# One convolution stage of a perceiver kernel: bias, output product and ternary-weight passes placed at other points of the stage

**Profiler page.** One profiled execution on the slowest core, in us unless ns is written; L12 is line 12 of the kernel. 1 busy time (PEld: TensorE's weight loads), 2 busy tenths in 40 slices (PEclk: granted clock), 3 DMA queues, 4 the chain that ended last, 5 costly groups with the idle time before them and its releaser, 6 DMA issues. The chain is left out here.

```text
span 1735.3 us, 23885 instructions
## 1 busy us (share of the span) xinstructions
PE 1564.1 (90%) x8246; PEld 908.9 (52%) x8248; DVE 1316.5 (76%) x3128; ACT 1156.9 (67%) x2168; POOL 255.2 (15%) x264
## 2 busy tenths in 40 slices
PE   6799999999999699999999999969774879788798
PEld 5466666666666244444444444445461745544676
DVE  3477777777777699999999999967886485496532
ACT  3466666666666599999999999928673324575431
POOL 3332332332330100000000000031001410410000
PEclk9899999999999699999999999979986959889998
DMA  5532432433432555555555555172001540550320
GB/s 161 154 140 103 146 139 105 146 136 108 146 132 87 139 130 124 134 126 122 128 123 134 127 122 127 50 247 103 2 1 55 121 105 1 133 125 1 121 97 25
DMA packets 103550, 192.01 MB, mean 111 GB/s; under 512 B 9093, under 2 KB 13221, under 8 KB 102918
## 3 DMA queue, kind: packets, MB, share of 16 engines
q1 hardware_dynamic: 103430, 190.49, 38.2%
HBM read 123.12 MB, written 51.42 MB: 101 GB/s over the span
## 5 line engine op out<-in xcount | busy, mean ns | idle before, releaser
L526 ACT ACTIVATE mix_probs<-l0x_bank 128x512 f32<-128x512 f32 x1024 | 509.2, 629 | 26.5 <-PE l0x_bank L587 26.5
L371 DVE CUSTOM_DVE_ANT_0 cm_above<-l0x_bank,cm_above 128x256 f32<-128x256 f32 x1024 | 372.8, 420 | 127.0 <-ACT cm_above L318 126.5
L560 DVE TENSOR_TENSOR mix_psums<-mix_psums,mix_probs 128x2048 f32<-128x2048 f32 x192 | 440.1, 2292 | 21.0 <-ACT mix_probs L526 1.2
L318 ACT ACTIVATE cm_above<-l0x_bank 128x512 f32<-128x512 f32 x512 | 280.1, 601 | 126.3 <-PE l0x_bank L403 125.9
L587 PE MATMUL l0x_bank<-l0x_qs,mix_ks 98*128 98x512 f32 x1024 | 282.4, 418 | 8.8 <-DMA l0x_qs<-mix_nm 8.6
L587 PEld LDWEIGHTS l0x_bank<-l0x_qs,mix_ks 98*128 98x128 f32 x1024 | 183.8, 189 | 174.1 <-ACT mix_probs L526 82.4
L606 PE MATMUL l0x_bank<-mix_probs,mix_v 128*32 128x512 f32 x2048 | 247.0, 600 | 0.0
L41 PE MATMUL l0x_bank<-cm_wv,cm_ctx 128*128 128x512 f32 x768 | 214.3, 414 | 0.0
L41 PE MATMUL l0x_bank<-cm_ctx,cm_wk 128*128 128x512 f32 x768 | 210.5, 411 | 1.4 <-DVE prep_q_lo L272 1.4
L41 PEld LDWEIGHTS l0x_bank<-cm_wv,cm_ctx 128*128 128x128 f32 x768 | 135.5, 189 | 54.8 <-issue 31.4
L41 PEld LDWEIGHTS l0x_bank<-cm_ctx,cm_wk 128*128 128x128 f32 x768 | 134.8, 188 | 54.5 <-issue 31.1
(11 more groups left out here) (349 smaller groups left out, 1793.8 us busy)
## 6 DMA issues: line engine op xcount, KB each, us to landing
mix_ks<-ctx_keys SPq DMA_DIRECT2D x192, 256.0 KB, 4.2
ctx_keys<-cm_k_cut SPq DMA_DIRECT2D x32, 1024.0 KB, 4.3
cm_ctx_raw<-ctxT SPq DMA_DIRECT2D x32, 512.0 KB, 6.5
ctx_values<-cm_v SPq DMA_DIRECT2D x16, 1024.0 KB, 5.3
mix_v<-ctx_values SPq DMA_DIRECT2D x64, 256.0 KB, 2.6
w_raw<-L_ffn_w SPq DMA_DIRECT2D x8, 1024.0 KB, 10.4
gu_raw<-L_ffn_w_gate SPq DMA_DIRECT2D x3, 1024.0 KB, 5.2
gu_raw<-L_ffn_w_up SPq DMA_DIRECT2D x3, 1024.0 KB, 5.2
```

The costliest lines, as they stand in the source:

```text
L318: nc.scalar.activation(above[n % MX_SLOTS][:], bank[:, b:b + 2, HALF:], ACT.Relu).then_inc(max_cut, 1)
L371: nc.vector.tensor_tensor_reduce(out=rest, in0=bank[:, b + j, 0:HALF], in1=rest, scale=1.0, scalar=-FAR, op0=ALU.add, op1=ALU.max, accum_o ...
L526: nc.scalar.activation(probs[n % NPROBS][:, j, t, :], bank[:, i % RING, :], ACT.Exp, scale=SCALE).then_inc(ring_read, 1)
L560: nc.vector.tensor_tensor(total[:], total[:], p[:, :, t, :], ALU.add).then_inc(tile_added, 1)
```

**Timings so far.**

| what | value |
| --- | --- |
| time, median of 3 runs | 1737.26 us (1737.1 to 1737.98) |
| time of the profiled execution | 1737.1 us |
| span of its trace | 1735.3 us |
| TensorE matmul busy | 1564.1 us (90%) |
| VectorE busy | 1316.5 us (76%) |
| ScalarE busy | 1156.9 us (67%) |
| GpSimd busy | 255.2 us (15%) |

**Task.**

```python
# dynamic convolution, added to the residual x (its input is the layer norm of x)
x_proj = x @ W_in.T + b_in                     # 512 x 512
for h in range(8):                             # 64 features each, taps KS = 3,3,7,7,11,11,21,21
    c = x_h @ Wc[h]                            # rank R = 4
    dyn = einsum('bnr,rk,rd->bnkd', c, A[h, :, :k], V[h])
    K_hat = alpha * dyn + (1 - alpha) * base[h, :k]
    o_h = einsum('bnkd,bnkd->bnd', K_hat, windows(x_h, k))
y = concat(o_h) @ W_out.T + b_out

# feed-forward: weights w1 (2048 x 512) and w2 (512 x 2048) are made ternary
def weight_quant(w):
    scale = 1.0 / clip(mean(abs(w)), 1e-05)
    return clip(round(w * scale), -1, 1) / scale
```

**Modification.**

- b_out is loaded to all 128 partitions, and GpSimd adds it to the four tiles of x once the norm has read them; the four matmuls that put it into the PSUM banks are gone.
- The product with W_out is done for all four tiles of `acc` after the loop, 48 matmuls in one sequence, into the four banks of `ps_a`, and starts when the last `ys` has been copied.
- ScalarE rounds and cuts all four pieces of w1 before its first copy of the loop. The magnitudes of w2 are taken in rounds 1 to 4, and w2 is rounded in rounds 11 to 14.
- The mean of w2 is totalled behind round 8 into a PSUM bank of its own, and VectorE takes it at round 9.
- The 42 static taps are put in another order: 28 before the loop and 14 in it, one in each of rounds 0 to 13.

```diff
--- before.py
+++ after.py
@@ -800,7 +800,7 @@
 
 HC, HR = 8, 8 * RANK
 UNDER_W2 = HT * D
-W2_MEAN = 13
+W2_MEAN, W2_ROUND = 8, 11
 DC = D // HC
 
 
@@ -830,7 +830,7 @@
         self.raw = s.sb("raw", [P, KT, D], F32)
         self.w = [w_in, [s.sb(f"w1{i}", [P, KT, D], F32R) for i in range(2)]]
         self.b_in = s.sb("b_in", [P, KT], F32)
-        self.b_out = s.sb("b_out", [1, D], F32)
+        self.b_out = s.sb("b_out", [P, D], F32)
         self.alpha = s.sb("alpha", [P, KT], F32)
         self.alpha2 = s.sb("alpha2", [2, KT], F32)
         self.sig = s.sb("sig", [P, 3, KT], F32)
@@ -887,7 +887,7 @@
         sp.wait_ge(taps_in, 64)
         sp.dma_start(scratch, padded[:]).then_inc(taps_out, 16)
         sp.dma_start(b_in[:], I["L0_attn_b_in"]).then_inc(small_in, 16)
-        sp.dma_start(b_out[:], I["L0_attn_b_out"].rearrange("(o d) -> o d", o=1)).then_inc(small_in, 16)
+        sp.dma_start(b_out[:], along_rows(I["L0_attn_b_out"])).then_inc(small_in, 16)
         sp.dma_start(base[:], I["L0_attn_base"]).then_inc(small_in, 16)
         sp.wait_ge(taps_out, 16)
 
@@ -981,14 +981,14 @@
         block, done = keep["block"], keep["done"]
 
 
+        beside = KT * RANK - 2
         EARLY_TAPS = [[(0, 0), (0, 1)], [(0, 2), (1, 0)], [(1, 1), (1, 2)], []]
-        FIRST_TAPS = [(1, tap) for tap in range(3, TAPS[1])] + [(2, tap) for tap in range(TAPS[2])]
-        widest = [(KT - 1, tap) for tap in range(TAPS[KT - 1])]
-
-        BESIDE = [widest[i + (i + 1) // 2:][:2 - i % 2] for i in range(KT * RANK)]
-        ADDED = [sum(map(len, EARLY_TAPS)) + len(FIRST_TAPS) + i + 1 + sum(map(len, BESIDE[:i])) for i in range(KT * RANK)]
-        assert sum(BESIDE, []) == widest and sum(BESIDE[:KT * RANK - 2], []) == widest
-        outs = [ps_a[:, 2, :], ps_a[:, 3, :], ps_b[:, 2, :], ps_b[:, 3, :]]
+        begun = [tap for taps in EARLY_TAPS for tap in taps]
+        rest = [(t, tap) for tap in range(MAXTAPS) for t in range(KT) if tap < TAPS[t] and (t, tap) not in begun]
+        rest.sort(key=lambda at: at[0] == KT - 1)
+        FIRST_TAPS, LATER_TAPS = rest[:-beside], rest[-beside:]
+        BEFORE = len(begun) + len(FIRST_TAPS)
+        assert all(t == KT - 1 for t, tap in LATER_TAPS)
 
         def window(t, tap):
             at0 = EDGE - TAPS[t] // 2 + tap
@@ -1000,6 +1000,14 @@
             sp.wait_ge(outer, KT)
             for i in range(w2.PIECES):
                 w2.load(sp, I["L0_ffn_w2"], i)
+
+        @block.gpsimd
+        def _(pool):
+
+            pool.wait_ge(normed_n, NORM_ALL)
+            pool.wait_ge(c.small_in, 48)
+            for t in range(KT):
+                nc.gpsimd.tensor_tensor(x[:, t, :], x[:, t, :], b_out[:], ALU.add).then_inc(added, 1)
 
         @block.scalar
         def _(act):
@@ -1025,24 +1033,19 @@
             for t in range(KT):
                 act.wait_ge(flipped, t + 1)
                 nc.scalar.copy(xflip[:, t, :], ps_a[:, t, :]).then_inc(xflip_n, 1)
-            def weights(n):
-
-                if n in (0, 1, 3, 5):
-                    w1.round(act, (n + 1) // 2)
-                elif n < 2 * w1.PIECES:
-                    w1.cut(act, n // 2 - 1 if n < 7 else w1.PIECES - 1)
-                else:
-                    if n == 2 * w1.PIECES:
-                        act.wait_ge(w1.cut_n, w1.PIECES)
-                    w2.magnitudes(act, n - 2 * w1.PIECES, c.aside[:])
+            for i in range(w1.PIECES + 1):
+                if i < w1.PIECES:
+                    w1.round(act, i)
+                if i >= 1:
+                    w1.cut(act, i - 1)
+            act.wait_ge(w1.cut_n, w1.PIECES)
 
             def high_part(t):
 
-                act.wait_ge(acc_n, ADDED[RANK * (t + 1) - 1])
+                i = RANK * (t + 1) - 1
+                act.wait_ge(acc_n, BEFORE + i + 1 + min(i, len(LATER_TAPS)))
                 nc.scalar.copy(at[0][:, t, :], acc[:, t, :]).then_inc(at_hi, 1)
 
-            weights(0)
-            weights(1)
             for i in range(KT * RANK):
                 act.wait_ge(y_full, i + 1)
                 if i >= 2:
@@ -1051,11 +1054,11 @@
                 nc.scalar.copy(ys[:, i % 2, :], ps_a[:, i % 2, :]).then_inc(y_read, 1)
                 if i >= RANK + 1 and (i - 1) % RANK == 0:
                     high_part((i - 1) // RANK - 1)
-                if i + 2 < 3 * w1.PIECES:
-                    weights(i + 2)
+                if 1 <= i <= w2.PIECES:
+                    w2.magnitudes(act, i - 1, c.aside[:])
+                if W2_ROUND <= i < W2_ROUND + w2.PIECES:
+                    w2.round(act, i - W2_ROUND)
             high_part(KT - 1)
-            for i in range(w2.PIECES):
-                w2.round(act, i)
 
         @block.vector
         def _(dve):
@@ -1109,18 +1112,19 @@
                 dve.wait_ge(acc_n, n)
                 nc.vector.tensor_tensor(acc[:, i // RANK, :], acc[:, i // RANK, :], prod[:, i % 2, :], ALU.add).then_inc(acc_n, 1)
                 n += 1
-                if i == W2_MEAN - 2:
-                    w2.mean(dve, ps_b[:, W2_MEAN % 2, 0:1])
-                for t, tap in BESIDE[i]:
-                    base_tap(n, t, tap)
+                if i < len(LATER_TAPS):
+                    base_tap(n, *LATER_TAPS[i])
                     n += 1
                 if i >= RANK + 2 and (i - 2) % RANK == 0:
                     low_part((i - 2) // RANK - 1)
+                if i == W2_MEAN + 1:
+                    w2.mean(dve, ps_b[:, 2, 0:1])
             low_part(KT - 1)
             for t in range(KT):
                 dve.wait_ge(out_full, t + 1)
-                nc.vector.tensor_tensor(x[:, t, :], outs[t], x[:, t, :], ALU.add).then_inc(added, 1)
-            dve.wait_ge(added, KT)
+                dve.wait_ge(added, KT + t)
+                nc.vector.tensor_tensor(x[:, t, :], ps_a[:, t, :], x[:, t, :], ALU.add).then_inc(added, 1)
+            dve.wait_ge(added, 2 * KT)
 
         @block.tensor
         def _(pe):
@@ -1160,30 +1164,13 @@
                 pe.wait_ge(xtok_n, t + 1)
                 nc.tensor.matmul(ps_a[:, t, :], mirror[:], xtok[:, t, :], start=True, stop=True).then_inc(flipped, 1)
             pe.wait_ge(xflip_n, KT)
-            pe.wait_ge(c.small_in, 48)
-            for t in range(KT):
-                nc.tensor.matmul(outs[t], keep["ones"][0:1, :], b_out[:], start=True, stop=False)
             pe.wait_ge(band_in, 16)
-
-            def outward(k):
-
-                pe.wait_ge(w_lo, 2 * KT)
-                pe.wait_ge(at_lo, k + 1)
-                for t in range(KT):
-                    tok = slice(P * t, P * t + P)
-                    ins = split_product(nc.tensor, outs[t], lambda _: at[0][:, k, tok], lambda _: at[1][:, k, tok],
-                                        lambda _: w[1][0][:, k, :], lambda _: w[1][1][:, k, :], steps=1, start=False, stop=(k == KT - 1))
-                    if k == KT - 1:
-                        ins.then_inc(out_full, 1)
-
             for i in range(KT * RANK):
                 t, r = i // RANK, i % RANK
                 if i >= 2:
 
                     pe.wait_ge(y_read, i - 1)
                     pe.wait_ge(c_read, i - 1)
-                if i == W2_MEAN:
-                    w2.total(pe, ps_b[:, i % 2, 0:1], keep["ones"])
                 for n in range(KT):
                     lo, hi = max(0, P * n - EDGE), min(TOK, P * n + P + EDGE)
                     j = lo - (P * n - EDGE)
@@ -1193,16 +1180,15 @@
                                                band[:, (2 * t + a) * RANK + r, j:j + hi - lo], start=(n == 0), stop=(n == KT - 1),
                                                skip_group_check=True)
                 ins.then_inc(y_full, 1)
+                nc.tensor.matmul(ps_b[:, i % 2, :], G[t][:, r, :], xp[:, t, EDGE:EDGE + TOK], start=True, stop=True).then_inc(c_full, 1)
                 if i == W2_MEAN:
-                    pe.wait_ge(w2.averaged, 1)
-                nc.tensor.matmul(ps_b[:, i % 2, :], G[t][:, r, :], xp[:, t, EDGE:EDGE + TOK], start=True, stop=True).then_inc(c_full, 1)
-                if i in (2 * RANK, 3 * RANK):
-                    outward(i // RANK - 2)
-
-            outward(KT - 2)
-            outward(KT - 1)
-
-        keep["done"] = [(added, KT)]
+                    w2.total(pe, ps_b[:, 2, 0:1], keep["ones"])
+
+            pe.wait_ge(y_read, KT * RANK)
+            pe.wait_ge(w_lo, 2 * KT)
+            outward_product(nc, pe, at, w[1], at_lo, w_lo, [ps_a[:, t, :] for t in range(KT)], out_full)
+
+        keep["done"] = [(added, 2 * KT)]
 
 
 def ternary_ffn(nc, I, keep):
```

**After the run.** Change in run time: +0.59%.

The changed kernel takes 1746.85 us (median of 6 runs, 1745.18 to 1754.47); the kernel before, its three earlier runs and three more together, takes 1737.18 us (1734.9 to 1740.88). The ratio is 1.0059, with a 95% interval of 1.0041 to 1.0078: slower, by 9.7 us between the medians, where 7.5 us were forecast. The profiled execution took 1745.77 us.

A forecast was written before the change was run, and what follows sets the result against it. The last of three engines to finish the banded-convolution stage was taken to set its end; +9.5 us at the last addition less 2.03 us at the square root gave +7.5 us, 1744.6 us, 8 times in 10 within 1741.5 to 1747.5.

The forecast's parts named there:

- Head of the loop: Start of the convolution loop: ScalarE's eight w1 passes put its first copy's end near 1210.0 us, starting VectorE 9.2 us later.
- Loop: Convolution rounds: with 14 taps instead of 21, about 6 of 9.2 us come back; last low part near 1248.7 us.
- allowance of 3 us: In the loop: 3 us on top of 35.6 us, for TensorE restarting after 13 idle us and ScalarE's extra passes.
- Tail: After the loop: 48 matmuls take 11.5 us; last addition ends near 1258.8 us instead of 1249.3, +9.5 us.
- The square root: Next norm: w2's rounding no longer stands in front of its square root, which gives back the wait of 2.03 us.
- GpSimd's additions of b_out to x: Convolution stage: GpSimd's four additions run where VectorE waits for TensorE anyway, so no cost was counted.
- The bias matmuls: Convolution stage: the removed bias matmuls lie ahead of ScalarE's long block, so removing them frees nothing.
- The sum: Whole change: last addition 9.5 us later, less the square root's wait of 2.03 us, gives +7.5 us.
- strongest counter-case: Loop start: ScalarE's passes do not hold the loop, VectorE goes on from 1203.4 us, time 1735.0 us; no separate chance given.

**Why the change made the kernel slower, and where the forecast held.**

**The main cause is ScalarE's block of eight passes over w1 ahead of its first copy in the loop.** The passes run from 1193.2 to 1208.9 us, and VectorE, which has done its taps at 1203.2 us, waits 6.29 us for the copy. With ScalarE's order put back and all else left as changed, the kernel took 1740.49 us, 0.11% above the kernel before instead of 0.59%, and the stage ended 6.8 us earlier. With those passes alone put ahead of the loop in the kernel before, the stage took 8.7 us more from its transposes to its end, and the kernel took 1751.2 us, again 0.59% above. The delay is not made up in the loop: from the first to the last product it took 36.1 us with the block and 36.2 us without.

**Head of the loop: right.** The forecast put the end of ScalarE's first copy, and VectorE's first product, near 1210.0 us; the product started at 1209.5 us. The seven taps that had moved ahead of the loop did disappear in the idle time, as forecast.

**Loop: right in size, wrong in what gives the time back.** The last low part was forecast at 1248.7 us and ended at 1247.67 + 0.69 = 1248.4 us. The forecast had about 6 us come back in the loop because VectorE has 14 taps in it instead of 21, and the loop did become 5.6 us shorter (36.1 instead of 41.7 us). But with the product with W_out put back into the loop of the changed kernel, and the 14 taps kept, the loop took 41.4 us, and 42.0 us in the kernel before with the eight passes moved, where product and all 21 taps are in it: with the product there TensorE holds up the loop, and seven taps less save VectorE next to nothing. With the product behind the loop they do save, 36.1 us against 38.5 us with 21 taps in the kernel before, but then the 24 matmuls are paid for in the tail. Together the two moves gave nothing: from the transposes to the last addition the stage took 71.7 us as changed, 71.5 us with the product back in the loop, and 71.7 us in the kernel before with only the eight passes moved. These kernels differ also in the bias and in the place of w2's mean, so what the seven taps do alone is not measured.

VectorE's passes in the loop were put at 35.6 us, though those that the forecast names add up to 35.0, and VectorE was busy for 34.7. The forecast's allowance of 3 us on top, for a slow restart of TensorE and for ScalarE's extra passes, came out as 3.1 us of waits: 1.7 us for TensorE, 0.7 us for ScalarE's copies and 0.7 us for its last high part. The slow restart shows in the granted clock; the rows are stretches of the changed kernel, with busy us of TensorE, its weight loads, VectorE, ScalarE and GpSimd, then the clock, the DMA share and GB/s:

```profile
1198.00:1207.00 9.00, 0.00 (x0) 0.00 (x0) 5.00 (x8) 9.00 (x6) 0.00 (x0) 0.73 0.00 0
1207.00:1211.00 4.00, 0.66 (x6) 0.69 (x8) 1.42 (x3) 3.97 (x4) 0.00 (x0) 0.50 0.00 0
1211.00:1215.00 4.00, 4.00 (x22) 2.13 (x20) 3.12 (x5) 3.31 (x5) 0.00 (x0) 0.50 0.00 0
1215.00:1220.00 5.00, 5.00 (x43) 3.08 (x41) 4.24 (x7) 3.70 (x6) 0.00 (x0) 0.92 0.01 2
1220.00:1230.00 10.00, 10.00 (x92) 6.38 (x88) 9.69 (x15) 3.96 (x7) 0.00 (x0) 1.00 0.01 2
```

TensorE stood still from about 1198 to 1210 us; its clock fell to 0.50 (1.2 GHz) and was 1.00 (2.4 GHz) again from 1220 us on. In the last of these rows TensorE is busy for 10.00 of 10 us and VectorE for 9.69, so neither has room for more work in the loop.

**Tail: right as a position, misleading as a cause.** The last addition was forecast at 1258.8 us and ended at 1258.1 us. The forecast charged the 24 additional matmuls behind the loop to the tail as a loss, and did not say that the loop which they leave gets shorter by them. The experiments show that these are one item that cancels: with the product put back into the loop of the changed kernel, VectorE's waits for TensorE grew from 1.7 to 6.8 us, the tail from the last low part to the last addition fell from 9.7 to 4.2 us, and the stage ended 0.1 us earlier. With the product moved behind the loop in the kernel before, the last low part came 3.1 us earlier, mainly as VectorE's wait for the mean of w2 fell from 2.7 to 0.4 us; the stage ended 1.1 us later, and the next norm's reciprocal came 0.7 us earlier. So the place of the product is worth about nothing in either kernel.

**The square root: right.** The wait of 2.03 us became 0.27 us, a gain of 1.8 us, as w2's rounding is over before the stage ends. Moving that rounding into the loop was not needed for it: with ScalarE's order put back, and also with the product alone moved behind the loop in the kernel before, the wait was 0.27 us too, since the longer tail lets the old order finish in time.

**GpSimd's additions of b_out to x: wrong.** The step of the forecast that failed said that they cost nothing, as they run where VectorE waits for TensorE anyway. They ran from 1177.1 to 1183.2 us, right across VectorE's early taps, and four taps of 0.49 or 0.75 us were shown with 1.1 to 1.6 us. The input's copies out of PSUM queue behind those taps, so the transposes, ScalarE's copies and its w1 block all started 1.7 us later in the stage. With the additions held until VectorE was idle the taps had their old durations and the first product came 1.7 us earlier. The Trainium skill, "SBUF — State Buffer", section "Who interferes with whom", says that VectorE and GpSimd share a pair of SBUF ports, that a VectorE instruction with two SBUF inputs contends with a GpSimd instruction that reads SBUF, that one in a two-port mode contends with GpSimd too, and that whichever starts first has the ports for its whole instruction while the other blocks. The trace agrees as far as it goes: taps of both kinds, which read SBUF, were held (1.58 us with two SBUF inputs, 1.51 us with one), and the copy from PSUM kept 0.74 us. Which mode the taps with one input ran in, no trace shows.

**The bias matmuls: right.** The forecast said that their removal frees nothing. The changed kernel's first convolution begins 33.0 us after the last addition of the cross-attention output instead of 35.0, but VectorE's first product waits for ScalarE's block; with ScalarE's order put back it waits for VectorE's own taps.

**The sum.** To the reciprocal of the next norm the changed kernel lost 8.7 us: 6.8 for ScalarE's order and 1.7 for GpSimd, and the remaining 0.2 us for the product's place, the taps and the square root together. (The 6.8 us are a difference of two kernels that both have no wait at the square root; a remainder as small as 0.2 us is not resolved by one trace of each kernel, as in the trace with the additions held a wait of 0.62 us for TensorE was missing from the loop.) The forecast said 7.5 us. It lacked the 1.7 us of its wrong step, the block took 15.6 us instead of the 16.3 it counted with, which hid 0.7 of them, and the square root gave back 1.8 us instead of 2.0. That the positions in absolute time agreed all the same is luck: the stage began 1.6 us earlier in this trace. The forecast's strongest counter-case, that ScalarE's passes would not hold the loop, did not happen.

**What is left open.** Of the 10.4 us by which the end of the feed-forward layer lies later in the two traces, 1.7 us arise behind the stage, in slow matmuls at its start. They are not shown to belong to the change: the kernel before with only the w1 passes moved has the same code there and the same waits in front of it (TensorE idle for 12.75 and 12.74 us), and it shows them too,

```profile
L1387 PE MATMUL tf_ps_b<-tf_xt,w_q x128: 387/389/767, 1278.9 to 1309.7; 128*128 128x512 f32 x128
```

and so did every other kernel run here; the one trace without them is the kernel before's. With one trace of each kernel it is open whether the kernel before has them in other executions. The Trainium skill, "TensorE: Matmul & The Clock Gate", section "What's actually happening", says that the same kernel measured different numbers of slow matmuls in different runs; no run here shows it, as no kernel has two traces. Nor do the times resolve anything below about 3 us: the runs of the kernel before alone reach from 1734.7 to 1747.6 us.

**What to carry to other kernels.**

In a loop that passes work between engines with two buffers, work placed ahead of an engine's first turn delayed every engine behind it in full here once their own early work was used up, while with the same work between its turns VectorE waited at most 1.4 us for ScalarE's copies; so compare the block's length with the other engines' work that does not need the loop. Before charging a move of matmuls to the end of a stage, look whether TensorE is full in the loop that they leave: if it is, the tail and the loop are one account and the move cancels. For the same reason, taking work off VectorE in the loop gives nothing while TensorE paces it. Work on an engine that is idle can still hold up its neighbour: here four GpSimd additions cost 1.7 us in one place and nothing some 25 us later.

**What was not expected of the hardware.**

Four additions of 128x512 in f32 on GpSimd took 6.14 us beside VectorE's taps and 4.94 us beside an idle VectorE, and the four taps beside them 1.12 to 1.58 us instead of 0.49 to 0.75 us; both engines are slowed, and VectorE's lost time is shown as busy time, not as idle time (1320.7 us busy in the whole span, against 1316.5). TensorE's slow stretch after an idle one differed without a reason visible in the program: of the matmuls with w1, which follow 11 to 13 us of idleness and a few transposes, the longest took 499 ns in one trace and 767 ns in the six others.
